# Summing eight row groups of Wo: three large GpSimd additions in a row, or seven small ones over seven supersteps

**Trace summary.** One profiled execution on the slowest core, in us unless ns is written; L12 is line 12 of the kernel. 1 busy time (PEld: TensorE's weight loads), 2 busy tenths in 40 slices (PEclk: granted clock), 3 DMA queues, 4 the chain that ended last, 5 costly groups with the idle time before them and its releaser, 6 DMA issues.

```text
span 556.3 us, 11133 instructions
## 1 busy us (share of the span) xinstructions
PE 511.2 (92%) x4215; PEld 346.7 (62%) x4215; DVE 425.2 (76%) x708; ACT 328.5 (59%) x639; POOL 34.2 (6%) x101
## 2 busy tenths in 40 slices
PE   5989999999999697789999889998799999999995
PEld 1334544445444254468866768778688888888873
DVE  2378777877787867858674776997898998998984
ACT  2444554455445254636655536885587888888772
POOL 2000000000001400000212000000000000000000
PEclk9999999999999797989999999998999999999998
DMA  8999888888897200335420210648867987985001
GB/s 330 328 359 392 328 327 323 326 321 324 335 372 290 93 2 2 99 128 219 161 75 2 82 70 17 287 156 315 322 259 250 390 310 272 373 323 205 0 2 40
DMA packets 35937, 122.45 MB, mean 220 GB/s; under 512 B 2609, under 2 KB 2609, under 8 KB 31282
## 3 DMA queue, kind: packets, MB, share of 16 engines
q1 hardware_dynamic: 35602, 121.27, 58.4%
q10 hardware_dynamic: 288, 0.52, 0.4%
HBM read 121.26 MB, written 0.52 MB: 219 GB/s over the span
## 4 chain that ended last, share of the span: by engine, by line
PE 45%; DVE 10%; ACT 4%; issue 2%; DVEq 0%; POOL 0%; ACTq 0%
PE score_banks L1055 15%; PE bank L1088 8%; PE score_banks L664 2%; PE score_banks L715 2%; DVE w_split L1834 2%; PE score_banks L864 2%; PE bank L674 1%; PE bank L1064 1%; PE score_banks L888 1%; PE bank L864 1%; PE score_banks L1011 1%; PE bank L664 1%; PE bank L538 1%; ACT w_split L1364 1%; ACT arena L1369 1%
## 5 line engine op out<-in xcount | busy, mean ns | idle before, releaser
L1134 ACT ACTIVATE xprobs<-score_banks,small 128x512 f32<-128x512 f32 (+1 forms) x104 | 67.8, 664 | 104.2 <-DVEq L1566 69.3
L1691 DVE TENSOR_TENSOR w_split<-arena,w_split 128x1024 fp32r<-128x1024 f32 x96 | 114.0, 1219 | 6.0 <-ACT w_split L1265 4.0
L1265 ACT ACTIVATE w_split<-arena 128x1024 fp32r<-128x1024 f32 x96 | 100.7, 1060 | 14.4 <-PE score_banks L1055 9.9
L492 PE MATMUL bank<-arena,wi_sb 128*64 128x512 f32 (+1 forms) x400 | 92.1, 601 | 6.7 <-DMA arena<-in_ctxT 6.7
L1055 PE MATMUL score_banks<-w_split,xg 128*128 128x512 f32 x384 | 88.8, 390 | 1.0 <-issue 1.0
L1575 DVE STREAM_TRANSPOSE xprobsT<-xprobs 128x1024 f32<-128x1024 f32 (+1 forms) x52 | 61.5, 1184 | 34.2 <-ACT xprobs L1134 32.8
L1055 PEld LDWEIGHTS score_banks<-w_split,xg 128*128 128x128 f32 x384 | 71.7, 188 | 16.9 <-ACT xg L1434 1.3
L1547 DVE TENSOR_REDUCE small<-score_banks 128x2 f32<-128x1024 f32 (+1 forms) x52 | 57.3, 1138 | 15.0 <-PE score_banks L523 15.0
L492 PEld LDWEIGHTS bank<-arena,wi_sb 128*64 128x64 f32 x400 | 26.7, 138 | 55.8 <-issue 54.3
L523 PE MATMUL score_banks<-k_full,hT 64*32 64x256 f32 (+1 forms) x1664 | 51.6, 381 | 9.4 <-ACT xprobs L1134 8.2
L538 PE MATMUL bank<-xprobsT,v_rows 128*64 128x256 f32 x392 | 48.5, 390 | 0.0
(11 more groups left out here) (305 smaller groups left out, 729.6 us busy)
## 6 DMA issues: line engine op xcount, KB each, us to landing
arena<-in_ctxT SPq DMA_DIRECT2D x23, 2048.0 KB, 8.8
arena<-in_w12T SPq DMA_DIRECT2D x32, 1024.0 KB, 5.2
arena<-in_w3T SPq DMA_DIRECT2D x16, 1024.0 KB, 5.6
arena<-in_fKT SPq DMA_DIRECT2D x4, 1024.0 KB, 7.9
arena<-in_fV SPq DMA_DIRECT2D x4, 1024.0 KB, 5.2
arena<-in_ctxT SPq DMA_DIRECT2D x4, 512.0 KB, 6.4
arena<-in_Wo SPq DMA_DIRECT2D x1, 2048.0 KB
arena<-in_kKT SPq DMA_DIRECT2D x1, 1024.0 KB, 11.1
```

The source lines that it names most:

```text
L492: last = pe.matmul(kp_bank[b][DH * h:DH * (h + 1), 0:half], wi_sb[:, k, :], ctx_buf[:, b, k, h * half:(h + 1) * half], start=(k == 0), sto ...
L1134: act.activation(xprobs[:, qb, 0:2 * width].rearrange("p (h n) -> p h n", h=2), score_banks[:, 2 * p:2 * p + 2, 256 * q:256 * q + width], ...
L1265: act.activation(w_split[:, i % 4, 0, :], raw, ACT.Copy).then_inc(part_high, 1)
L1691: return dve.tensor_tensor(w_split[:, i % 4, 1, :], raw, w_split[:, i % 4, 0, :].bitcast(F32), ALU.subtract)
```

**Timings so far.**

| | us |
|---|---|
| three runs | 557.70, 557.62, 558.61 (median 557.7) |
| the profiled execution, its own time | 558.0 |
| its span, first to last instruction | 556.3 |
| its mean granted TensorE clock | 0.972 |
| TensorE busy in the span | 511.2 (92%) |
| VectorE busy | 425.2 (76%) |
| ScalarE busy | 328.5 (59%) |
| GpSimd busy | 34.2 (6%) |

**Reference program.**

```python
# x: 1 x 256 x 512, ctx: 1 x 25088 x 512, wi: 512 x 64, Wo: 1024 x 512
h = layernorm(x)
qp, kp, vp = h @ wi, ctx @ wi, ctx @ wi          # one head of 64 features
head = qp + softmax(qp @ kp.T / 8) @ vp           # over 25,088 keys
x = x + tile(head, 16) @ Wo + bo                  # the same head 16 times
x = x + attention_block(layernorm(x), ...)        # eight 512 x 512 matrices
x = x + mixture_of_8_experts(layernorm(x), ...)   # two experts of eight for each row
```

**Change tried.**

`fold_wo` is cut into seven additions of one group to one (128 x 512 each). The list `wo_sums` names them: four that put groups 4 to 7 onto 0 to 3, two that put 2 and 3 onto 0 and 1, and one into `wo_sum`. One is issued at the end of each of supersteps 3 to 9, behind `place_fade(u)`. The first waits for the loads (`wo_in`), each later one for the one before it. GpSimd's loop over supersteps 2 to 9 is written out, since the supersteps now differ, and TensorE waits for the count 7.

```diff
-            def fold_wo():
-                pool.wait_ge(wo_in, 48)
-                pool.tensor_tensor(wo_sb[:, 0:4, :], wo_sb[:, 0:4, :], wo_sb[:, 4:8, :], ALU.add).then_inc(ev("wo_summed"), 1)
-                pool.wait_ge(ev("wo_summed"), 1)
-                pool.tensor_tensor(wo_sb[:, 0:2, :], wo_sb[:, 0:2, :], wo_sb[:, 2:4, :], ALU.add).then_inc(ev("wo_summed"), 1)
-                pool.wait_ge(ev("wo_summed"), 2)
-                pool.tensor_tensor(wo_sum, wo_sb[:, 0, :], wo_sb[:, 1, :], ALU.add).then_inc(ev("wo_summed"), 1)
+            wo_sums = ((0, 0, 4), (1, 1, 5), (2, 2, 6), (3, 3, 7), (0, 0, 2), (1, 1, 3), (None, 0, 1))
+
+            def fold_wo(i):
+                to, a, b = wo_sums[i]
+                if i == 0:
+                    pool.wait_ge(wo_in, 48)
+                else:
+                    pool.wait_ge(ev("wo_summed"), i)
+                pool.tensor_tensor(wo_sum if to is None else wo_sb[:, to, :], wo_sb[:, a, :], wo_sb[:, b, :],
+                                   ALU.add).then_inc(ev("wo_summed"), 1)
...
-            with pool.Fori(2, LAST - 2, 2) as u:
-                denominators(u, 0)
-                place_fade(u, 0)
-                denominators(u + 1, 1)
-                place_fade(u + 1, 1)
-            fold_wo()
-            for u in range(LAST - 2, LAST + 1):
+            for u in range(2, LAST + 1):
                 denominators(u, u % 2)
                 place_fade(u, u % 2)
+                if 3 <= u < 3 + len(wo_sums):
+                    fold_wo(u - 3)
...
-            pe.wait_ge(ev("wo_summed"), 3)
+            pe.wait_ge(ev("wo_summed"), 7)
```

**Estimate beforehand.** TensorE was taken to bound the kernel, with a stall in superstep 10. Removing it gives back 6.1 us, all other parts priced 0: 557.7 - 6.1 = 551.6 us, range 549.8 to 553.0, chance 0.70.

**After the run.** Change in run time: -1.1%.

The changed kernel took 552.2 us (median of four runs, 550.65 to 552.37) against 557.7 for the kernel before (556.27 to 558.61). The ratio is 0.989, with a 95% interval of 0.987 to 0.992: faster by 5.5 us in the medians, where 6.1 was forecast. The profiled execution took 552.37 us, 5.6 less than that of before.

The account below looks back on a forecast made before the run.

Parts of the forecast that it names:

- The gap's cause: Superstep 10: TensorE idles 4.70 us because GpSimd's three large additions hold up VectorE's small operations by 5.23 us.
- two slices: Two slices of TensorE's granted clock, between about 181 and 209 us, dipping from 9 to 7 mid-stage.
- What comes back: Without the stall the reduction opening superstep 11 comes at 195.06, not 201.18 us; 6.1 us reach the end.
- Rival 2: Only VectorE's lost time comes back, the slow clock's share being made up elsewhere: gain 5.2 us, 552.5 us; chance 0.10.
- The price of the seven additions: Supersteps 3 to 9: additions of 1.27 us hide under VectorE's two reductions, 0.90 us to spare; priced 0, at most 5.2.
- 0.53 us was slack: Superstep 10: VectorE's chain lost 5.23 us, TensorE idled 4.70 of it, so 0.53 us of delay was taken as harmless.
- rival 3: Each of the seven additions still delays VectorE's chain, giving back 5.2 of the 6.1 us: 556.8 us; chance 0.05.
- The written-out loop: GpSimd's stream grows by some 30 small instructions for six more copies of the superstep's body; priced 0.
- the wait for Wo: Superstep 3's first addition waits for Wo's load, thought to have landed some 30 us earlier; priced 0.
- the count of 7: TensorE waits for the seventh addition, due about 12 us before superstep 11 reads the sum; priced 0.
- Rival 1: The half-speed clock at the stage's end, 217.28 to 220.90 us, goes too: 1.5 us more, 550.1 us; chance 0.10.
- Rivals 3 and 4: Delayed additions (rival 3); the other adds that small gaps let TensorE's clock fall: 558.9 to 571.9 us, chance 0.03.

Follow-up runs that it names:

- e3: The changed kernel without any of the seven additions, TensorE reading the first group alone, so the output lacks the rest; 551.0 us.
- e2: The changed kernel with all seven small additions in a row behind superstep 9; 552.6 us.
- e1: The kernel before with only GpSimd's loop written out, the three large additions left in a row behind it; 558.2 us.
- e9: The changed kernel measured once more, unaltered; 550.7 us.
- e5: The kernel before with five extra matmuls, their result overwritten, filling TensorE's gap in superstep 10; 555.3 us.
- e4: The changed kernel with each addition waiting until the two reductions have ended, so it runs beside VectorE's small chain; 557.6 us.
- e6: The changed kernel with the sum in four additions, of 2, 2, 2 and 1 groups, in supersteps 3 to 6; 551.5 us.
- e10: The changed kernel with four more matmuls, overwritten or unread, in TensorE's gaps of supersteps 11 and 12; 548.3 us.
- e7: The changed kernel with the old three additions, of 4, 2 and 1 groups, one each in supersteps 3 to 5; 553.1 us.

**Why the prediction was right.**

*The gap's cause.* Right: GpSimd's large additions held up VectorE's small chain: it shows when they are cut (the changed kernel), when they are absent (e3), when only their grain changes (e2), and not when the loop alone changes (e1). One reading of the earlier trace rows was wrong without harm: the second of the "two slices" is the one from 208.6 us, so it shows the end of the stage and not this gap.

*What comes back.* 6.12 us forecast from the rhythm of the reductions, 6.30 measured by D. The 0.46 us ahead of superstep 3, and 0.1 us each in the last supersteps and behind the stage, make 5.6 of it in the profiled time. That the whole gain would reach the end held in these two executions (327.26 and 327.32 us behind the output projection). In the medians it was 5.5 us in the first comparison and 7.7 in e9's, so that the median came within 0.6 us of the forecast is in part luck. e5 gives the two terms: 5.2 us of VectorE's waiting and 1.1 of clock. Rival 2 (552.5 us, no share for the clock) is wrong by that 1.1.

*The price of the seven additions.* Right at 0 (e3), and the cover is what was named, the two reductions. But the margin rested on an error: "so 0.53 us was slack". The runs show none. In e2, e4, e5 and e6 the lateness of 2.23, 6.83, 5.24 and 0.14 us in all was passed on to D within 0.03 us. The term was mis-sized because 4.70 us of idle time ahead of a group of matmuls isn't all of its waiting; the waits inside the group don't show as a gap. It hid in the forecast, because 6.12 came from the reductions, and showed in the rivals: rival 3 priced delayed additions at 5.2 us, and e4 measured 6.83.

*The written-out loop, the wait for Wo, the count of 7.* Right at 0 (e1; the addition in superstep 3 started on time).

*Rival 1, the clock at the stage's end.* Wrong for this change: the stretch stayed at 0.50. Its claim that 1.5 us could be had there was right (e10, 1.4). The range's lower end, 549.8, lies 0.3 us below this rival and not the half microsecond that the text gives; nothing hangs on it.

*Rivals 3 and 4, additions that still delay the chain, and small gaps that cost the clock.* Neither occurred in the changed kernel. In e4, which brings the delay about on purpose, seven gaps of about 0.5 us left the clock at 1.00; behind e7's gap of 1.72 us it fell, behind e2's of 1.71 it didn't.

*What I had not reckoned with* is a granted clock behind the stage, right behind it and 140 us later, that differs between executions and moves a median by 1.5 us.

**What to carry to other kernels.**

When a tiny VectorE operation takes microseconds, compare its end with GpSimd's ends; if they agree to some 0.02 us each time, it is likely waiting for that one instruction, and what is left of that instruction is the price, not GpSimd's total. Cut the GpSimd work into pieces that fit beside VectorE operations that don't wait (here reductions from PSUM, 2.3 us), and start each at a point where such an operation has just begun. And measure slack by delaying something on purpose: the gap in the timeline was less than the whole wait here (0.55 of 0.98 us).

**What the runs showed of the hardware that was not expected.**

A small VectorE operation that comes in the 0.08 us between two GpSimd additions gets through, so seven short ones in a row (9.38 us) held the chain up by 2.23 us and three long ones (8.3 us) by 5.23. With GpSimd memsets in place of the additions, the two-input operations passed (0.16 us) and the copies waited to the memset's end (0.97 and 1.64 us). TensorE's clock fell behind one gap of 1.72 us (0.52 from 1.2 us on) and not behind one of 1.71. Four otherwise useless matmuls kept it at 1.00 at the end of the stage, where 16 matmuls then took 1.95 us and not 3.68.
